# Loading the residual last, shifting on VectorE, moving masks to ScalarE and adding a bias by identity products in a decoder layer's prologue

**Trace summary.** The page is one execution under the profiler, slowest core; times in us unless marked ns, Lnnn a source line. Parts: engine busy times, 40 slices in busy tenths (PEclk is TensorE's granted clock), DMA queues, the critical chain, the costliest instruction groups (busy, mean ns, idle before and its releaser), DMA issues.

```text
span 172.8 us, 4818 instructions
## 1 busy us (share of the span) xinstructions
PE 113.5 (66%) x1898; PEld 83.0 (48%) x1898; DVE 132.9 (77%) x380; ACT 103.9 (60%) x185; POOL 73.9 (43%) x111
## 2 busy tenths in 40 slices
PE   0061994448455579889999999877556866666340
PEld 0060663438444467658778777645314533333230
DVE  6999988996895422258798798897299799999941
ACT  3891397000065555876876876645656989998540
POOL 3389999960266100113343433232020155555552
PEclk9999999876999656999999999997855799999975
DMA  2798299100000000000000000000000010000001
GB/s 87 242 391 355 64 292 288 60 0 4 0 0 2 4 0 4 0 4 4 4 0 6 4 0 4 4 0 0 0 4 0 0 34 30 30 30 31 10 24 61
DMA packets 3807, 8.97 MB, mean 52 GB/s; under 512 B 677, under 2 KB 1830, under 8 KB 3658
## 3 DMA queue, kind: packets, MB, share of 16 engines
q1 hardware_dynamic: 3786, 8.67, 14.8%
HBM read 6.75 MB, written 1.13 MB: 46 GB/s over the span
## 4 chain that ended last, share of the span: by engine, by line
DVE 36%; PE 34%; ACT 19%; issue 7%; POOL 3%; DVEq 0%; POOLq 0%
PE PB L734 15%; PE PA L734 13%; ACT Tz L360 7%; DVE KM L541 6%; DVE sm L677 5%; DVE U L669 4%; DVE st L481 4%; DVE U L690 2%; ACT U L326 2%; ACT x L311 2%; PE PB L928 2%; ACT X L306 2%; DVE U L607 2%; DVE Tz L589 2%; PE PB L858 1%
## 5 line engine op out<-in xcount | busy, mean ns | idle before, releaser
L360 ACT ACTIVATE Tz<-PA 128x2048 f32<-128x2048 f32 x16 | 30.1, 1878 | 15.7 <-PE PA L734 15.7
L589 DVE TENSOR_SCALAR Tz<-Tz 128x1024 f32<-128x1024 f32 x32 | 21.6, 698 | 13.7 <-ACT Tz L360 13.7
L734 PE MATMUL PA<-QT,KM 32*128 32x128 f32 x512 | 20.6, 302 | 3.2 <-ACT Tz L360 3.2
L734 PEld LDWEIGHTS PA<-QT,KM 32*128 32x128 f32 x512 | 17.5, 203 | 7.6 <-issue 7.6
L311 ACT ACTIVATE x<-x,nb,rs 128x128 f32<-128x128 f32 x20 | 8.6, 512 | 18.2 <-POOL nb L269 18.2
L734 PE MATMUL PB<-Tz,vx 128*32 128x128 f32 x512 | 18.4, 285 | 1.2 <-DVE Tz L589 1.2
L928 PE MATMUL PB<-Ws,U 128*128 128x128 f32 x64 | 10.9, 304 | 12.4 <-ACT U L431 12.4
L256 POOL COPY vx<-Vc 128x128 f32<-128x128 f32 x16 | 7.0, 441 | 24.7 <-PE PB L734 24.1
L541 DVE TENSOR_SCALAR KM<-KT,rowmask 128x512 f32<-128x512 f32 x16 | 16.3, 1091 | 1.5 <-ACT KT L316 1.5
L272 POOL TENSOR_SCALAR ve<-mv 128x2 f32<-128x2 f32 x8 | 3.4, 425 | 28.5 <-DVE mv L484 28.5
L734 PEld LDWEIGHTS PB<-Tz,vx 128*32 128x32 f32 x512 | 13.5, 113 | 4.0 <-DVE Tz L589 1.7
(11 more groups left out here) (105 smaller groups left out, 270.3 us busy)
## 6 DMA issues: line engine op xcount, KB each, us to landing
Tz<-kpad SPq DMA_DIRECT2D x1, 2048.0 KB, 11.4
x<-xrev SPq DMA_DIRECT2D x4, 256.0 KB, 4.7
x1T<-ctxT SPq DMA_DIRECT2D x2, 512.0 KB, 7.8
xp<-xprm SPq DMA_DIRECT2D x1, 1024.0 KB, 11.8
out<-U SPq DMA_DIRECT2D x8, 128.0 KB, 1.9
Wf<-wfn SPq DMA_DIRECT2D x1, 768.0 KB, 9.8
U<-U SPq DMA_DIRECT2D x2, 384.0 KB, 7.6
Ws<-heads_w SPq DMA_DIRECT2D x1, 384.0 KB, 7.0
```

The source lines that it names most:

```text
L360: a.activation(Eb[:, h:h + 2, :].rearrange("p u k -> p (u k)"), PA[:, :], ACT.Exp, scale=float(DH) ** -0.5).then_inc(exped, 1)
L589: v.tensor_scalar(Eb[:, u % 4, :], Eb[:, u % 4, :], E50, EM50, ALU.min, ALU.max).then_inc(clipped, 1)
L734: return t.matmul(o, l, r, start=start, stop=stop)
```

**Timings so far.**

- time, median of 3 runs: 173.55 us (173.19 to 176.45)
- profiled execution, its own time: 174.61 us
- span of the profile: 172.8 us
- busy: PE, DVE, ACT, POOL: 113.5, 132.9, 103.9, 73.9 us
- `KS` copied from PSUM: 17.46 to 18.06 us
- input `U` complete on VectorE: 19.83 us
- weight sums on VectorE: 1.74 us
- last product of the convolution ends: 43.30 us
- first turn of `yT` on VectorE begins: 43.35 us
- transfers, slices of 4.32 us, 0 to 34.6 us: 87 242 391 355 64 292 288 60 GB/s

**Computes.**

```python
xn = layernorm(x) * ln_gamma + ln_beta
h  = dA * h + dB * u          # scan over the 128 tokens
y  = C.h + D_param * u
a  = x + (y @ W_out.T + b_out)
x  = layernorm(x + a)         # x is added twice: 2x + y W_out + b_out
x  = layernorm(x + xattn(x, ctx_1024, mask, W_q, W_k, W_v, W_o))
x  = layernorm(x + ffn(x, w_gate, w_up, w_down))
```

**Modification.**

- The loads of `Wf` (the feed-forward weights) and `xp` (x for the residual) are issued later: `Wf` on ScalarE's DMA queue after the tap stores, `xp` on SyncE's queue after the load of `Tz`. Two of the four tap stores go to ScalarE's queue.
- The shift by 32 rows, two transfers before, is three copies of 32 rows on VectorE.
- The weight sums come on VectorE before the masks; their product with ones stands ahead of the convolution, not in its middle.
- For the last two quarters of the batch the four masked key copies are made by ScalarE straight from PSUM; VectorE makes those of the first two.
- GpSimd no longer forms 2x + b_out. VectorE doubles `xp` in the residual instruction, and `b_out` enters the output banks through one product with the identity per bank (four right after the convolution, the fifth before the last group).
- Two of GpSimd's four clearings of `U` move ahead of the norm terms.

Semaphore declarations and unchanged context are left out.

```diff
@@ -156,6 +156,11 @@
+        def store_kernel(eng, c):
+            eng.dma_start(kpad[c:c + 1, (L - 1) * 32:].rearrange("a (q n) -> (a q) n", q=8),
+                          KS[32 * c:32 * c + 8, :, :].rearrange("q r d -> q (r d)")).then_inc(kp_dma, 16)
@@ -176,26 +181,14 @@
             sp.dma_start(kpad[:, 0:(L - 1) * 32], zrow[:, :]).then_inc(kz_dma, 16)
-            sp.dma_start(Wf[:, :, :], wfn).then_inc(ld_f, 16)
-            sp.dma_start(xp[:, :, :], xprm).then_inc(ld_xp, 16)
-            def shift(half):
-                sp.wait_ge(z_ready, 4)
-                s = slice(64 * half, 64 * half + 64)
-                sp.dma_start(U[0:T - L, 1, s, :], U[L:T, 0, s, :]).then_inc(u_dma, 16)
...
             sp.wait_ge(kz_dma, 16)
-            for c in range(4):
-                sp.dma_start(kpad[c:c + 1, (L - 1) * 32:].rearrange("a (q n) -> (a q) n", q=8),
-                             KS[32 * c:32 * c + 8, :, :].rearrange("q r d -> q (r d)")).then_inc(kp_dma, 16)
-            shift(0)
+            for c in range(2):
+                store_kernel(sp, c)
             sp.wait_ge(kp_dma, 16 * 4)
...
                          bass.AP(kpad.tensor, 0, [[32, 128], [KROWS * 32, 4], [1, L * 32]])).then_inc(tz_dma, 16)
-            shift(1)
+            sp.dma_start(xp[:, :, :], xprm).then_inc(ld_xp, 16)
             sp.dma_start(mk8[:, :], mask).then_inc(ld_mask, 16)
@@ -225,6 +218,14 @@
+            def clear_rows(k):
+                i, a, b = ((1, 96, 128), (2, 64, 128), (3, 64, 128), (3, 32, 64))[k]
+                signal(g.memset(U[a:b, i, :, :], 0.0), u_zero, k + 1)
+            clear_rows(0)
+            clear_rows(1)
@@ -233,16 +234,8 @@
-            for k, (i, a, b) in enumerate(((1, 96, 128), (2, 64, 128), (3, 64, 128), (3, 32, 64))):
-                signal(g.memset(U[a:b, i, :, :], 0.0), u_zero, k + 1)
-            pool.wait_ge(ld_xp, 16)
-            pool.wait_ge(ld_rows, 16)
-            for i in range(4):
-                s = slice(4 * i, 4 * i + 4)
-                did(g.tensor_tensor(xp[:, s, :], xp[:, s, :], xp[:, s, :], ALU.add))
-                signal(g.tensor_tensor(xp[:, s, :], xp[:, s, :],
-                                       boutB.unsqueeze(1).to_broadcast([128, 4, D]), ALU.add), xb_ready, i + 1)
+            clear_rows(2)
+            clear_rows(3)
             for p in range(2):
@@ -313,8 +306,13 @@
                 act.wait_ge(k_proj, c + 1)
-                a.activation(KT[:, 4 * c:4 * c + 4, :], PB[c % 2][:, :].rearrange("p (b t) -> p b t", b=4),
-                             ACT.Copy).then_inc(k_ready, 1)
+                keys = PB[c % 2][:, :].rearrange("p (b t) -> p b t", b=4)
+                if c < 2:
+                    a.activation(KT[:, 4 * c:4 * c + 4, :], keys, ACT.Copy).then_inc(k_ready, 1)
+                else:
+                    for m in range(4):
+                        ins = a.activation(KM[:, m, 4 * c:4 * c + 4, :], keys, ACT.Copy, scale=rowmask[:, m:m + 1])
+                    ins.then_inc(k_ready, 1)
                 act.wait_ge(v_proj, c + 1)
@@ -329,12 +327,17 @@
             a.activation(KS[0:104, :, :], PB[2][0:104, :].rearrange("p (r d) -> p r d", d=32), ACT.Copy).then_inc(ks_ready, 1)
+            act.wait_ge(ks_ready, 1)
+            act.wait_ge(kz_dma, 16)
+            for c in range(2, 4):
+                store_kernel(act, c)
+            act.dma_start(Wf[:, :, :], wfn).then_inc(ld_f, 16)
             keys_evac(0)
...
+            act.wait_ge(ld_rmask, 16)
             for c in range(1, 4):
@@ -534,16 +537,18 @@
+            dve.wait_ge(z_ready, 4)
+            for q in range(3):
+                v.tensor_copy(U[L * q:L * q + L, 1, :, :], U[L * q + L:L * q + 2 * L, 0, :, :]).then_inc(u_dve, 1)
+            dve.wait_ge(ld_f, 16)
+            v.tensor_reduce(wsum[:, :], Wf[:, :, :], AX.X, ALU.add, apply_absolute_value=True).then_inc(wsum_ready, 1)
             dve.wait_ge(ld_rmask, 16)
-            for c in range(4):
+            for c in range(2):
                 dve.wait_ge(k_ready, c + 1)
...
                 ins.then_inc(km_ready, 1)
-            dve.wait_ge(ld_f, 16)
-            v.tensor_reduce(wsum[:, :], Wf[:, :, :], AX.X, ALU.add, apply_absolute_value=True).then_inc(wsum_ready, 1)
@@ -566,9 +571,10 @@
                 dve.wait_ge(wout_done, i + 1)
-                dve.wait_ge(xb_ready, bs[-1] // 4 + 1)
-                v.tensor_tensor(x1[:, s, :], xp[:, s, :], PB[W_BANK[i]][:, 0:128 * len(bs)]
-                                .rearrange("p (b e) -> p b e", e=D), ALU.add).then_inc(s1_ready, 1)
+                dve.wait_ge(ld_xp, 16)
+                v.scalar_tensor_tensor(out=x1[:, s, :], in0=xp[:, s, :], scalar=2.0,
+                                       in1=PB[W_BANK[i]][:, 0:128 * len(bs)].rearrange("p (b e) -> p b e", e=D),
+                                       op0=ALU.mult, op1=ALU.add).then_inc(s1_ready, 1)
                 dve.wait_ge(s1_ready, i + 1)
@@ -757,31 +763,38 @@
-            pe.wait_ge(u_dma, 16 * 2)
+            pe.wait_ge(wsum_ready, 1)
+            pe.wait_ge(const_set, 3)
+            pe.wait_ge(vc_ready, 3)
+            mm(PB[3][:, 0:3], ones[:, :], wsum[:, :]).then_inc(wsum_done, 1)
+            pe.wait_ge(u_dve, 3)
             pe.wait_ge(u_act, 4)
...
             for c in range(32):
-                if c == 16:
-                    pe.wait_ge(wsum_ready, 1)
-                    pe.wait_ge(const_set, 3)
-                    pe.wait_ge(vc_ready, 4)
-                    mm(PB[3][:, 0:3], ones[:, :], wsum[:, :]).then_inc(wsum_done, 1)
                 for j in range(4):
...
             pe.wait_ge(k_ready, 4)
+            pe.wait_ge(vc_ready, 4)
             pe.wait_ge(mw_ready, 1)
+            pe.wait_ge(ld_rows, 16)
+            def out_bias(i):
+                n = len(GROUPS[i])
+                mm(PB[W_BANK[i]][:, 0:128 * n], idt, boutB.unsqueeze(1).to_broadcast([128, n, D]), stop=False)
...
                     pe.wait_ge(s1_ready, 4)
+                    out_bias(4)
                 for b in GROUPS[i]:
                     o = 128 * (b - GROUPS[i][0])
-                    ins = mm(PB[W_BANK[i]][:, o:o + 128], yT[:, b, :, :].rearrange("p i r -> p (i r)"), Wout)
+                    ins = mm(PB[W_BANK[i]][:, o:o + 128], yT[:, b, :, :].rearrange("p i r -> p (i r)"), Wout,
+                             start=False, stop=b == GROUPS[i][-1])
                 ins.then_inc(wout_done, 1)
@@ -816,7 +829,7 @@
                 if b == 0:
-                    pe.wait_ge(km_ready, 4)
+                    pe.wait_ge(km_ready, 2)
                 for m in range(4):
@@ -864,6 +877,8 @@
+            for i in range(4):
+                out_bias(i)
             out_weights(0)
```

More of the change, by code:

```diff
@@ L138, in program @@
         kp_dma, tz_dma = sems("kp_dma tz_dma")
-        var0, rstd0, nb0_ready, nb1_ready, xhat_ready, z_ready, u_dma, u_act, pb_zero = sems("var0 rstd0 nb0_ready nb1_ready xhat_ready z_ready u_dma u_act pb_zero")
+        var0, rstd0, nb0_ready, nb1_ready, xhat_ready, z_ready, u_dve, u_act, pb_zero = sems("var0 rstd0 nb0_ready nb1_ready xhat_ready z_ready u_dve u_act pb_zero")
         conv_done, yT_ready = sems("conv_done yT_ready")
-        wout_done, s1_ready, xb_ready, var1, rstd1, x1_ready, x1_last, x1t_done, x1T_ready = sems(
-            "wout_done s1_ready xb_ready var1 rstd1 x1_ready x1_last x1t_done x1T_ready")
+        wout_done, s1_ready, var1, rstd1, x1_ready, x1_last, x1t_done, x1T_ready = sems(
+            "wout_done s1_ready var1 rstd1 x1_ready x1_last x1t_done x1T_ready")
         wsum_ready, wsum_done, mw_ready = sems("wsum_ready wsum_done mw_ready")
```

**Predicted.** The prediction took ScalarE's queue to become the gate of the first state-space sum, which would end 7 us earlier (36.3 instead of 43.3 us); less 2.3 us for bias products, net about 4.7 us: 168.8 us, range 166.3 to 172.3.

**Effect.** The edit saved 3.6% of the run time.

| | before | changed |
|---|---|---|
| time, median | 173.72 us (173.19 to 176.45) | 167.85 us (167.46 to 169.66) |
| ratio, 95% interval | | 0.964 (0.957 to 0.971) |
| profiled execution, its span | 174.61, 172.8 us | 169.66, 167.9 us |
| last product of the convolution ends | 43.30 us | 36.70 us |
| first score product begins | 59.35 us | 55.06 us |

The kernel became 5.9 us faster. The profiled execution of the changed kernel is the slowest of its four, and it is late from the first load on: ScalarE's first activation starts at 5.64 us, and at 4.08 in the profile before, though the loads ahead of it are the same.

What follows compares the result with a forecast made beforehand.

Steps and rivals of the forecast that it cites:

- the shift's transfers: Ahead of the state-space sum in the kernel before: its first half starts at 32.81 us, behind the DMA shift.
- the late `Tz`: Load of Tz: TensorE's 4.05 us stall delays the Toeplitz store; with the change it lands near 28 us instead of 32.
- the three ends: Ahead of the sum: Tz lands near 28 us, VectorE's copies and weight sum end by about 27, ScalarE's queue about 28.4.
- ScalarE's queue as the gate: Ahead of the sum: four shift copies (4.30 us) from 19.83, then seven evacuations at about 0.6 us, ending about 28.4.
- what freed the middle of the sum: Second half of the sum, at 39.67 us behind 11.07 us of masks and the weight sums: the change lets it run unsplit.
- the stall and the late loads: Kernel build on TensorE: issuing Wf and xp later removes about 3 us of the 4.05 us stall.
- the bias: Between sum and first output product: four products of 1536 columns, 3.1 us, 0.75 us hidden, 2.3 us lost; fifth mostly hidden.
- The feared stop of TensorE beside the residual's load: During the sum: xp's megabyte in flight holds up TensorE's code by 3 us; part of the 176 us case; slower 0.07.

**Why the prediction was right, and where it missed.**

Forecast were 168.8 us; measured were 167.85, from 173.72.

**The main cause.** The first state-space sum on TensorE ends 6.6 us earlier (36.70 us instead of 43.30), because it starts earlier (30.07 instead of 32.81), no longer held by the DMA shift, and is not stopped for 2.94 us in its middle. Both belong together. With only the shift by 32 rows put back on the DMA, the changed kernel took 173.29 us: TensorE waited 5.29 us ahead of the sum, and 5.4 of the 5.9 us were gone. But the same move alone in the kernel before made it slower, 177.49 us beside 174.86: the sum began 3.5 us earlier and then stood 10.14 us in its middle, since the weight sums came behind sixteen masks on VectorE. So the shift paid only in the kernel where VectorE's list ahead of the weight sums had become short.

The prediction took the shift's transfers for what the sum waited for, and put the late `Tz` down to a stall of TensorE in the build of the taps. The transfers cost more by holding up `Tz`: in the kernel before, their second half landed at 32.77 us, only 0.8 us after `Tz` (31.96). With the shift alone moved to VectorE, and the stall as long as ever (4.29 us), `Tz` took 7.6 us instead of 11.4 and landed at 28.42.

**Right: the three ends.** The prediction had VectorE's copies and weight sum done by about 27 us, ScalarE's queue as the gate at 28.4, the sum from 29 to 36.3. The profile shows 27.43, 29.39, and the sum from 30.07 to 36.70, in an execution that began 1.5 us late; with that taken off, 0.4 to 1.1 us sooner than forecast. By this estimate the sum ended about 8 us earlier (6.6 and 1.5) and not 7, which fits a gain of 5.9 us and not 4.7. The way of counting, each engine's list from the moment its input is whole, with durations of the old trace, held.

**Missed: what freed the middle of the sum.** The prediction saw that 11.07 us of masks held the weight sums back and put the cure down to the change as a whole, with the sums first. With the sums back behind the masks and their product again in the middle, TensorE didn't wait in the changed kernel: the sums ended at 29.53 us, the middle was reached at 32.36. The masks had become short, from 1.26 to 1.49 us each beside GpSimd's adds to 0.48, and fewer. With only GpSimd's work on the residual (the doubling and the bias) left out of the kernel before, its last twelve masks took 4.84 us instead of 11.07, the stop of 2.94 us went, and the time fell from 174.86 to 171.58 us (ratio 0.978, 0.958 to 0.998, so the size of the gain is open). That the change also relieves VectorE by taking work from GpSimd was not in the sum. Whether the half of the masks moved to ScalarE was needed as well was not tried; they took 2.42 us for four there, on the path. Nor were the two tap stores on ScalarE's queue, or the clearings moved ahead, tried alone.

The Trainium skill, in "SBUF — State Buffer", section "Who interferes with whom", states that a `tensor_scalar` in a 2-port mode of VectorE and a GpSimd instruction take one shared port pair in turn, and that the later one blocks fully. By that rule, if the masks run in such a mode, a mask that starts during one of GpSimd's adds does its work only after the add; the trace agrees in kind, with masks that ended 0.28 to 0.29 us after adds of 1.1 to 1.3 us, and took 0.48 us where GpSimd was idle.

**Mis-sized: the stall and the late loads.** The prediction expected 3 us of TensorE's 4.05 us stall in the kernel build to go. It fell to 1.54 us, and over six further traces it is 1.8 to 2.1 us with the loads late and 4.1 to 4.4 with them early, so that the loads set it is shown. But with the loads put back early the kernel took 168.47 us, no slower beyond its scatter. `Tz` did not need the shorter stall to land near 28 us: with the stall back it was issued at 20.24 and landed at 28.03, in 7.8 us instead of 10.8, as `Wf` and `xp` were done by then. What is left of the delay at the sum's start (about 2 us, through ScalarE's queue) was mostly not seen at the end, as the sum and the stretch behind it ran 1.2 us shorter there, at a higher granted clock (1.00 instead of 0.64 in the sum). By the medians this term was worth 0.6 us, which the scatter doesn't resolve.

**Mis-sized: the bias.** The four identity products were priced at 2.3 us on the path. Without them the sum's end to the first residual took 1.63 us instead of 3.26, and the kernel 166.64 us instead of 167.85: they cost 1.2 to 1.6 us. That the stretch from the sum's end to the first score product became 2.31 us longer (18.36 instead of 16.05), just as much as forecast, is in part luck: without the products it was still 16.95 us. What the other 0.9 us are is open; the granted clock there was 0.89, and 0.93 in the kernel before.

The feared stop of TensorE beside the residual's load did not come: the megabyte was in flight until 32.45 us, and the sum ran from 30.07 in one piece.

**What to carry to other kernels.**

When a transfer is replaced by copies on an engine, look first at what stands behind those copies in that engine's list; the same move was worth 5.4 us in one kernel and cost 2.6 in the other. A slow instruction in a row that mixes durations should be split by what the neighbouring engines did at the time: the twelve masks' 11.07 us hid 1.26 to 1.49 us each beside GpSimd's adds and 0.47 to 0.51 beside its short instructions. And a stall that a change removes is worth only what its end adds to the slowest queue behind it.

**What the hardware showed beyond that.**

- The load of `Tz` (2 MB) took 7.6 us with little else in flight (the kernel before with the shift on VectorE) and 7.8 with the other loads early, 10.1 to 10.8 us beside `Wf` and `xp`, and 11.4 to 12.0 us beside the shift transfers. The second half of the shift, 384 KB issued behind it, needed 11.7 to 13.1 us; three copies of 32 rows on VectorE, which replaced both halves, took 4.45 us.
- TensorE stalled in the kernel build after the same 223 recorded products in each trace, for 1.5 to 2.1 us with the loads of `Wf` and `xp` late and for 4.05 to 4.4 us with them early. In all eight traces one DMA packet of 16 KB, of the kind "instruction", landed 1.3 to 1.4 us before TensorE went on: at 15.56 us ahead of 16.83 in the kernel before, at 14.28 ahead of 15.72 in the changed one. That it held TensorE's code is argued, not shown. The Trainium skill, in "Runtime: NRT & Kernel Launch", section "Instruction fetch mechanics", states that a sequencer fetches its code in 16 KiB blocks by a DMA queue of its own while the block before runs, and that the cost is mostly hidden. If the stall is this, the trace differs: it was not hidden here, and it grew with the traffic: the packet's transfer began at 14.5 to 14.9 us with the loads early and at 11.9 to 13.4 with them late.
